# A two-layer adaLN network on one core: one block closed without the GpSimd drain, passes over x spread over the query tiles, constants made earlier

**Profile.** How to read it: one execution, slowest core, us unless ns; L and a number is a source line. 1 busy time by engine, 2 the same in 40 slices (tenths; PEclk the granted TensorE clock), 3 DMA queues, 4 the chain that set the end, 5 groups by cost and what they waited for, 6 DMA issues and landing times. The chain is left out here.

```text
span 1681.8 us, 23213 instructions
## 1 busy us (share of the span) xinstructions
PE 1508.4 (90%) x8509; PEld 1261.0 (75%) x8509; DVE 1169.0 (70%) x2251; ACT 697.7 (41%) x1289; POOL 532.7 (32%) x520
## 2 busy tenths in 40 slices
PE   8876759999994699999987999999987899989997
PEld 7443649999994566666645888888866789979996
DVE  6674786674001778787638778787856888899996
ACT  1044124545442222222222333333326767767774
POOL 2412025555552022222314000000004555556666
PEclk9877569999997799999997999999998999999999
DMA  5545829999973101111013000000013100000001
GB/s 200 226 137 170 277 69 291 278 293 273 290 217 94 52 26 62 51 38 38 25 50 113 1 25 26 26 26 25 13 34 120 51 13 26 1 1 26 14 26 38
DMA packets 128624, 158.23 MB, mean 94 GB/s; under 512 B 14336, under 2 KB 96376, under 8 KB 127488
## 3 DMA queue, kind: packets, MB, share of 16 engines
q1 hardware_dynamic: 115296, 135.80, 24.9%
q0 software_dynamic: 9216, 12.59, 3.7%
q10 hardware_dynamic: 4000, 8.37, 1.4%
HBM read 122.35 MB, written 33.60 MB: 93 GB/s over the span
## 5 line engine op out<-in xcount | busy, mean ns | idle before, releaser
L2234 POOL TENSOR_TENSOR ff_hid_lo<-ff_hid,ff_hid_hi 128x512 fp32r<-128x512 f32 x128 | 172.7, 1353 | 148.2 <-ACT ff_hid_hi L2143 146.8
L1225 PE MATMUL h_ps<-xT,w 128*128 128x128 f32 x1536 | 192.9, 284 | 1.1 <-ACT xT L936 1.1
L1225 PEld LDWEIGHTS h_ps<-xT,w 128*128 128x128 f32 x1536 | 186.3, 197 | 1.7 <-issue 1.7
L2522 PE MATMUL ff_down<-ff_w_hi,ff_hid_hi 128*128 128x256 f32 x512 | 147.3, 288 | 7.6 <-POOL ff_hid_lo L2234 4.5
L2523 PE MATMUL ff_down<-ff_w_lo,ff_hid_hi 128*128 128x256 f32 x512 | 145.6, 284 | 0.0
L2524 PE MATMUL ff_down<-ff_w_hi,ff_hid_lo 128*128 128x256 f32 x512 | 145.6, 284 | 0.0
L116 POOL TENSOR_TENSOR ff_rstd<-ff_var,minus_half 128x4 f32<-128x4 f32 x24 | 26.0, 1083 | 360.3 <-DVE ff_var L111 356.2
L1106 DVE TENSOR_TENSOR biased_y<-y_ps,b_rows 128x256 f32<-128x256 f32 x48 | 20.4, 424 | 156.1 <-PE y_ps L1236 152.2
L1319 PE MATMUL k_ring<-w_hi,hT_hi 128*128 128x512 f32 x256 | 118.3, 462 | 9.9 <-DVE hT_lo L1479 6.4
L1660 PE MATMUL k_acc<-wide_rows,hk 128*128 128x512 f32 x256 | 119.6, 599 | 4.1 <-ACT wide_rows L1604 4.1
L1319 PE MATMUL q_ring<-w_hi,hT_hi 128*128 128x512 f32 x256 | 109.8, 429 | 8.8 <-PEq L99 6.8
(11 more groups left out here) (419 smaller groups left out, 3683.5 us busy)
## 6 DMA issues: line engine op xcount, KB each, us to landing
w<-in_L_ffn_W_dram SPq DMA_DIRECT2D x48, 1024.0 KB, 5.8
w<-in_L_ffn_W_dram SPq DMA_DIRECT2D x48, 256.0 KB, 6.0
expert_sum_dram<-f_zero SPq DMA_DIRECT2D x8, 1024.0 KB, 15.1
b_rows<-in_L_ffn_b_dram SPq DMA_DIRECT2D x48, 128.0 KB, 8.3
x<-in_L_attn_x_dram SPq DMA_DIRECT2D x4, 1024.0 KB, 12.0
h_dram<-hg SPq DMA_DIRECT2D x8, 512.0 KB, 3.0
hk<-expert_sum_dram SPq DMA_DIRECT2D x8, 512.0 KB, 4.2
hT_hi<-expert_sum_dram SPq DMA_DIRECT2D x8, 512.0 KB, 4.9
```

Source lines behind the costliest of these rows:

```text
L1225: last = pe.matmul(h_ps[:, e % 2, s * KD + c, :], w1[:, e % RING, s, k, c::KD], xT[:, e % 2, k, :], start=(k == 0), stop=(k == KD - 1))
L2234: pool.tensor_tensor(hid_lo[:, m % PARTS, :], hid[:, m % WHOLES, :], hid_hi[:, m % PARTS, :].bitcast(F32), ALU.subtract).then_inc(part_low, 1)
L2522: pe.matmul(into, hid_hi[:, m % PARTS, tile], high[:, c, :], start=(c == 0 and j % 2 == 0), stop=False)
```

**Old kernel.**

- runs: 1674.59, 1678.65, 1681.48 us
- span of the profiled execution: 1681.8 us
- its own time: one of the three runs; the highest, 1681.48, is within 0.3 of its span
- PE busy: 1508.4 us (90%)
- DVE busy: 1169.0 us (70%)
- ACT busy: 697.7 us
- POOL busy: 532.7 us
- mean granted clock of TensorE: 0.938 of full speed

**Reference program.**

```python
# attention half: Performer encoder; GA is the gate row of the modulation
qf = softmax_feats(q, proj, True); kf = softmax_feats(k, proj, False)
kv = einsum('bnhm,bnhd->bhmd', kf, v)
attn = einsum('bnhm,bhmd->bnhd', qf, kv) / einsum('bnhm,bhm->bnh', qf, kf.sum(1))[..., None]
out1 = layernorm(x + attn @ Wo, ln1_g, ln1_b)
h = elu(out1 @ W1 + b1)
y = layernorm(out1 + h @ W2 + b2, ln2_g, ln2_b)      # x = x + GA * y
# second half: wave network on the modulated rows of x
hid = rows @ W1 + b1
hid = hid + (cos(theta) * w_re + sin(theta) * w_im) * (w_im * sin(theta + 0.1 * hid)) * 0.1
out = relu(hid) @ W2 + b2
```

**Change tried.** It has four parts.

1. The experts' block is opened with `no_gpsimd_drain=True`: POOL's closing instruction of the block, a drain, is left out. The barrier and `clear_signals()` with its own drains stay.
2. `row_vectors` (but for GA * ln2_g) and `wave_start` move from the networks into the experts' DVE stream, behind the bias additions of the experts 32 to 35, with the ELU bias addition that stood at the head of the networks. SP loads `ln1_b` and `b2` (128 KB each) for this in the experts. The tables lie in the space of `g.flip`.
3. GA * ln2_g moves to POOL in the queries, beside GA * ln2_b. SP brings both by eight broadcasts, now behind the loads of the first three groups of rows.
4. In the queries the four passes over x become eight of 128x1024, and each of POOL's ten instructions waits for its own count of `normed`, that is for the end of DVE's last operation of a tile: the two multiplications for the second and third tile, pass n for tile n + 4.

```diff
@@ experts @@
+            ln_rows = t.sb("ln_rows", [P, 2, D])
-            with nc.Block() as block:
+            with nc.Block(no_gpsimd_drain=True) as block:
+                    for i, name in enumerate(("ln1_b", "b2")):
+                        sp.dma_start(ln_rows[:, i, :], a[f"L1_attn_{name}"].partition_broadcast(P)).then_inc(ln_rows_in, 16)
+                    def wave_angles():
...
+                    def wave_parts():
...
+                    def wave_offsets():
...
+                    def elu_rows():
+                        v.mark(dve.tensor_tensor(g.b1_elu[:], g.b1_elu[:], g.elu_const[:], ALU.add))
+                        dve.wait_ge(ln_rows_in, 32)
+                        v(dve.tensor_tensor(ln_rows[:, 0, :], ln_rows[:, 0, :], ln_rows[:, 1, :], ALU.add))
+                        v(dve.tensor_tensor(g.w2_sum[:], ln_rows[:, 0, :], g.w2_sum[:], ALU.subtract))
+                        if e == CONSTS_AT:
+                            dve.wait_ge(cols_in, 16 * (3 + 2 * KD + 4))
+                            wave_angles()
+                        if e == CONSTS_AT + 1:
+                            wave_parts()
+                        if e == CONSTS_AT + 2:
+                            wave_offsets()
+                        if e == CONSTS_AT + 3:
+                            elu_rows()
@@ queries, SP @@
-                for b in range(B):
-                    sp.dma_start(mod[:, b, SA, :], a["L1_attn_ln2_b"].partition_broadcast(P)).then_inc(ln2_b_in, 16)
                 for n in (1, 0, 2):
                     load(n)
+                for b in range(B):
+                    sp.dma_start(mod[:, b, SA, :], a["L1_attn_ln2_b"].partition_broadcast(P)).then_inc(ln2_in, 16)
+                for b in range(B):
+                    sp.dma_start(mod[:, b, CA, :], a["L1_attn_ln2_g"].partition_broadcast(P)).then_inc(ln2_in, 16)
@@ queries, POOL @@
-                pool.wait_ge(ln2_b_in, 16 * B)
-                pool.tensor_tensor(mod[:, :, SA, :], mod[:, :, GA, :], mod[:, :, SA, :], ALU.mult).then_inc(x_shift, 1)
-                pool.wait_ge(x_shift, 1)
-                for b in range(B):
-                    x = g.x[:, b * TB:(b + 1) * TB, :]
-                    pool.tensor_tensor(x, x, mod[:, b:b + 1, SA, :].to_broadcast([P, TB, D]), ALU.add)
+                pool.wait_ge(ln2_in, 16 * 2 * B)
+                for i, s in enumerate((SA, CA)):
+                    pool.wait_ge(normed, i + 2)
+                    pool.tensor_tensor(mod[:, :, s, :], mod[:, :, GA, :], mod[:, :, s, :], ALU.mult).then_inc(ln2_gated, 1)
+                pool.wait_ge(ln2_gated, 1)
+                for n in range(NG):
+                    pool.wait_ge(normed, n + 4)
+                    x = g.x[:, n * G:(n + 1) * G, :]
+                    pool.tensor_tensor(x, x, mod[:, n // 2:n // 2 + 1, SA, :].to_broadcast([P, G, D]), ALU.add)
@@ networks @@
-                for i, name in enumerate(("ln1_g", "ln1_b", "b2", "ln2_g")):
-                    sp.dma_start(vec[:, i, :], a[f"L1_attn_{name}"].partition_broadcast(P)).then_inc(vec_in, 16)
+                sp.dma_start(ln1_g[:, 0, :], a["L1_attn_ln1_g"].partition_broadcast(P)).then_inc(ln1_g_in, 16)
-                act.wait_ge(b1_ready, 1)
-                        act.wait_ge(angles, 1)
-                        act.wait_ge(wave_consts, 1)
-                def wave_start():
...
-                def row_vectors():
-
-                    dve.wait_ge(vec_in, 64)
-                    v(dve.tensor_tensor(vec[:, LN1_B, :], vec[:, LN1_B, :], vec[:, B2, :], ALU.add))
-                    v(dve.tensor_tensor(vec[:, LN1_B, :], vec[:, LN1_B, :], g.w2_sum[:], ALU.subtract))
-                    v(dve.tensor_tensor(gain, mod[:, :, GA, :], vec[:, LN2_G:LN2_G + 1, :].to_broadcast([P, B, D]), ALU.mult))
-                v(dve.tensor_tensor(b1_elu[:], b1_elu[:], g.elu_const[:], ALU.add))
-                        if n == 0 and c == 4:
-                            row_vectors()
-                    if n == 0:
-                        wave_start()
```

More of the change, by code:

```diff
@@ L595, with wave_tables @@
 FOLD_SLOT, ELU_SLOT, WAVE_SLOT = 3, 5, 7
+CONSTS_AT = 32
+B1, THETA, W_RE, W_IM, AMP, SINE, COSINE = range(7)
+TURN = 1.0 / (2.0 * 3.141592653589793)
+FULL = 6.283184
+STEP = 0.1 * TURN
+def wave_tables(g):
+    part = g.flip[:, 0:2 * CF].rearrange("p (i c) -> p i c", i=2)
+    return [part] + [g.flip[:, 2 * CF + i * CF * B:2 * CF + (i + 1) * CF * B].rearrange("p (c b) -> p c b", b=B) for i in range(3)]
 def expert_choice(nc, mk, g, a):
@@ L1106, in add @@
                         dve.tensor_tensor(biased_y[:, e % 2, :], y_ps[:, e % 2, :], b2_rows[:, e % RING, :], ALU.add).then_inc(y_biased, 1)
+                    def wave_angles():
+                        wav, (part, b1, offset, angle) = g.wav, wave_tables(g)
+                        v(dve.tensor_scalar(part[:, 0, :], wav[:, THETA, :], TURN, None, ALU.mult))
+                        v(dve.tensor_scalar(part[:, 0, :], part[:, 0, :], ROUND, ROUND, ALU.add, ALU.subtract))
+                        v(dve.scalar_tensor_tensor(wav[:, THETA, :], part[:, 0, :], -PI2_HI, wav[:, THETA, :], ALU.mult, ALU.add))
+                        v(dve.scalar_tensor_tensor(wav[:, THETA, :], part[:, 0, :], -PI2_LO, wav[:, THETA, :], ALU.mult, ALU.add))
+                        v(dve.tensor_scalar(wav[:, THETA, :], wav[:, THETA, :], TURN, None, ALU.mult))
@@ new lines, in wave_parts @@
+                    def wave_parts():
+                        wav, (part, b1, offset, angle) = g.wav, wave_tables(g)
+                        for i, ahead in ((0, 0.0), (1, 0.25)):
+                            v(dve.tensor_scalar(part[:, i, :], wav[:, THETA, :], ahead, ROUND, ALU.add, ALU.add))
+                            v(dve.tensor_scalar(part[:, i, :], part[:, i, :], ROUND, ahead, ALU.subtract, ALU.subtract))
+                            v(dve.tensor_tensor(part[:, i, :], wav[:, THETA, :], part[:, i, :], ALU.subtract))
@@ new lines, in wave_offsets @@
+                    def wave_offsets():
+                        wav, (part, b1, offset, angle) = g.wav, wave_tables(g)
+                        spread = lambda i: wav[:, i, :].unsqueeze(2).to_broadcast([P, CF, B])
+                        dve.wait_ge(consts_out, 1)
+                        v(dve.tensor_tensor(b1, g.wave_const[:], spread(B1), ALU.add))
+                        v(dve.scalar_tensor_tensor(offset, b1, STEP, spread(THETA), ALU.mult, ALU.add))
+                        v(dve.tensor_scalar(angle, offset, FULL, None, ALU.mult))
@@ L1736, in performer_queries @@
         kv_out = lambda b: f.sums[:, b].rearrange("p k n -> p (k n)").rearrange("p (c d) -> p c d", c=CH)
-        kv_in, ln2_b_in = mk.sem("kv_in"), mk.sem("ln2_b_in")
-        h_in, y_out, x_shift = [mk.sem(f"q_h_in{i}") for i in range(HQ)], [mk.sem(f"q_y_out{i}") for i in range(HQ)], mk.sem("x_shift")
+        kv_in, ln2_in, ln2_gated = mk.sem("kv_in"), mk.sem("ln2_in"), mk.sem("ln2_gated")
+        h_in, y_out = [mk.sem(f"q_h_in{i}") for i in range(HQ)], [mk.sem(f"q_y_out{i}") for i in range(HQ)]
         turned, turn_high, turn_low = mk.sem("q_turned"), mk.sem("q_turn_high"), mk.sem("q_turn_low")
@@ L2035, in networks @@
 def networks(nc, mk, g, a, y_dram, out):
-    TURN = 1.0 / (2.0 * 3.141592653589793)
-    FULL = 6.283184
-    STEP = 0.1 * TURN
     use = ring_order()
@@ L2068, in networks @@
         b1_elu, ln1_col, wav, gain_col = g.b1_elu, g.ln1_col, g.wav, g.gain_col
-        vec = t.sb("ff_vec", [P, 4, D])
-        LN1_G, LN1_B, B2, LN2_G = range(4)
-        B1, THETA, W_RE, W_IM, AMP, SINE, COSINE = range(7)
-        part = t.sb("ff_part", [P, 2, CF])
-        b1, offset, angle = t.sb("ff_b1", [P, CF, B]), t.sb("ff_offset", [P, CF, B]), t.sb("ff_angle", [P, CF, B])
+        ln1_g, ln1_b = t.sb("ff_ln1_g", [P, 1, D]), g.w2_sum[:].unsqueeze(1)
+        part, b1, offset, angle = wave_tables(g)
         b2 = t.sb("ff_b2", [P, 1, D])
@@ L2333, in base_gain @@
                     v.sync()
-                    v.mark(dve.tensor_tensor(base[n % 2], rows[:, n % 2], vec[:, LN1_G:LN1_G + 1, :].to_broadcast([P, G, D]), ALU.mult))
+                    if n == 0:
+                        dve.wait_ge(ln1_g_in, 16)
+                    v.mark(dve.tensor_tensor(base[n % 2], rows[:, n % 2], ln1_g[:].to_broadcast([P, G, D]), ALU.mult))
                 def base_offset(n):
                     v.sync()
-                    v.mark(dve.tensor_tensor(base[n % 2], base[n % 2], vec[:, LN1_B:LN1_B + 1, :].to_broadcast([P, G, D]), ALU.add))
+                    v.mark(dve.tensor_tensor(base[n % 2], base[n % 2], ln1_b.to_broadcast([P, G, D]), ALU.add))
                     dve.sem_inc(based, 1)
```

22 lines of the change are left out of this document (2 added, 20 removed).

**Forecast.** PE, busy 90%, was taken to bound the kernel, with holes to shrink. Terms -5.2 - 5.0 - 6.0 = -16.2 us from 1678.65 gave 1662.4, rounded to 1662.5 us; range 1655 to 1672.

**Effect.** The kernel now needs 1.0% less time.

| | before | the change |
|---|---|---|
| median (runs) | 1680.07 us (4) | 1660.14 us (4) |
| lowest and highest | 1674.59, 1682.26 | 1659.69, 1664.87 |
| span of the profiled execution | 1681.8 | 1658.0 |
| ratio, 95% interval | | 0.9898 (0.9877 to 0.992) |

The forecast was 1662.5 us, the range 1655 to 1672; the change is faster by 1.0%. In all runs of the study, the experiments' included, 75 of the kernel before have a mean of 1677.9 us (standard error 0.4) and ten of the change 1661.6 (0.9): 16.3 us. The two spans differ by 23.8 us, and that is not the effect: an execution's time is at least 1.7 us above its span, so the profiled execution of before took 1683.5 us or more and was a long one.

What follows compares the result with a forecast made beforehand.

Steps and rivals of the forecast that it cites:

- Term 1: Crossing from experts to keys: leaving out POOL's closing drain saves 5.2 us (0 to 6.2).
- two bounds: Experts-to-keys crossing: 6.2 us if all the difference is in the removed drain, 0 if POOL pays at the next.
- The first rival: Experts-to-keys crossing: the drain's price moves to the next drain, in the clearing, so nothing is gained there; 1667.6 us, chance 0.33.
- Term 2: Queries, image 0: PE's hole before L1970 shrinks by 3.5 us, its matmuls by 1.5; -5.0 us (-3.5 to -6.5).
- the clock's half: Queries, matmuls of L1970 behind the hole: half of the 2.96 us lost to the low clock returns, taken as 1.5.
- the zero for the passes: Queries: POOL's ten new instructions cost nothing, each fitting before L1810 with some 0.8 us to spare.
- The slower rival: Queries, L1810 in tiles 2 to 11: passes collide with DVE and PE idles; +12.5 us at full price, 1691, chance 0.04.
- the full sum: Queries: all ten POOL instructions hold DVE at full price, 10 x 2.35 = 23.5 us.
- Term 3: Networks, turn of group 2: PE's hole shrinks by 5.0 us to 1.0, plus 1.0 of clock; -6.0 us (-3 to -7.5).
- The three loads less: Networks: fewer loads, named with the ELU bias addition at the head, are worth tenths of a us at best.
- The second rival: Queries and networks: holes shrink less because the next waiter is as late; both gains halve, to -5.5 us, chance 0.13.
- The work in the experts: Experts: the operations moved onto DVE and two added loads fit into its pauses; cost 0 (0 to +1 us).

Runs made afterwards that it cites:

- the drain alone: Kernel before with the experts' block closed without POOL's drain and nothing else; 1677.93 us, ratio 1.0001; measured again 1673.96 us, ratio 0.9974.

**Why the prediction was right, point by point.**

**The sum.** Over the traces, stage by stage: the crossing -5.24; the queries 362.6 us (mean of nine) in place of 368.6 (mean of five, without the part), -6.0; the networks 414.1 (nine) in place of 421.1 (five), -7.0; the keys +1.8. That is -16.4 us. The means of the runs have -16.3, with an error of 1.0. The forecast's -16.2 has the same total from terms 2 and 3 that are each 1 us short, and a loss that it lacked; that these cancel to a tenth is luck. The places and the waits of all three terms were right.

**Term 1** (-5.2): right at the place, -5.24. Of its two bounds, 6.2 and 0, the value stood nearer the upper one for the right reason: the drain's own record in the trace has 5.24 us, so "the profile shows no row for a drain" is true of the views and not of the trace. "All of it lies on the path" holds up to the first load. To the end the runs give 2.5 us in the kernel before and 4.1 in the change, each with an error of 1.1; what is lacking is seen as clock in the keys' stage of three traces. The first rival, that the price moves to the next drain, is refuted by the 5.27 us of the drain alone and by the 0.17 of that next drain. The Trainium skill's figure (VectorE: DVE Perf Modes, section "The DRAIN you can't avoid", a constant of about 12 ns) is for the drains at a program's beginning and end; it is not the price of this one, which closes a block after 96 indirect DMAs: 5.24 us.

**Term 2** (-5.0): the stage gained 6.0. The wait was read to a tenth (hole 2.37, foretold 2.3), the clock's half was a coin: 5.38 us in one trace of the change and 3.69 in the other, at the same hole, and 2.3 us in the whole stage. What is weak is the reason behind the zero for the passes. I made the zero hang on their phase, 0.8 us of slack before L1810. The phase is as foretold (no `q_shift` over 0.18), but most of the gain doesn't need it: with the waits gone the Wo product's hole is the same 2.36 us, since the late landing moves POOL away, and the stage loses some 2.1 us at the same clock; with the passes in the wrong phase PE still has no hole in the trace. What the Trainium skill says of the shared ports (SBUF — State Buffer, section "SBUF: two separate sides") agrees with the rows: DVE is held for the rest of a pass, up to 2.30 us.

**The slower rival** took a wait of DVE for a hole of PE. The price was per instruction, 2.35 us, and should have been what is left of it behind the tile's slack; at 0.6 to 1.1 us a tile PE's rows show nothing left. The runs of that kernel stand 4.3 us above the change all the same, so the price isn't shown to be nothing; it is far from the 23.5 of the full sum.

**Term 3** (-6.0): -7.0. The hole came out at 1.02 us where 1.0 was forecast, by naming ACT as the next to be late, and hole and clock together at 6.1: from the first transposes to those of group 3 it is 6.1 us less, the foretold 6.0. "The three loads less are worth tenths at best" missed 1.0 us at the first turn: the first load is used 5.86 to 5.90 us after its issue in all nine traces with the constants' part and 6.73 to 6.84 in the five without, so it is the part, though which of its edits does it was not tried. And the dip in item 3 wasn't in the sum: 1.1 us of hole, because DVE's conversion takes 2.28 us there and not 3.42. It is a tie with POOL, decided within 0.02 us. DVE has its 2.28 in all nine traces with the part and 3.42 in three of the five without; the two traces of the drain alone have 2.28 too, with the constants where they were. So whether the part decides the tie is not shown. The 1.5 us of clock behind it, in the two profiled executions, don't belong to the change. The second rival, that the holes shrink by half, didn't come.

**The work in the experts** (0): right; PE is as full, and the stretch from the first scatter to the last is 275.6 us in both kernels.

**The profiled execution.** I took it for one of the three runs, with a time within 0.3 us of its span, and so for an ordinary one. The time is at least 1.7 us above the span in every run, so it was none of the three, and it was some 5.6 us longer than the mean. Of that 2.6 lie ahead of the last scatter (526.78, mean of the fourteen traces 524.2) and about 2 in the networks. It did little harm, as the terms were read at their places.

**What to carry to other kernels.**

Read the wait at its place and then ask who is late next; both of PE's holes here came out to a tenth that way. Before a schedule is built around a port conflict, look at whether the engine that is held has anyone waiting: SP's order of loads had already moved POOL off the tile in which the wait was longest, and the ten waits for tiles were worth some 2 us beside it. And where a stage begins with holes, count on the clock giving or taking some microseconds that no instruction explains: measure at the place as well as in the whole, and compare traces that had the same clock there.

**What was not expected of the hardware.**

A drain on POOL costs more the more indirect DMAs were issued since the last one, 5.24 us after 96, 0.37 after four and 0.17 after none, although every transfer had ended and been waited for; issued in the middle of the experts it cost the runs nothing that they can tell. And equal instructions don't take equal time here: the ten runs of the change lie within 9 us, the 75 of the kernel before within 14. In the traces 7 us of it arise before the experts' first gather, for a reason that stays open; the keys' stage lies between 352.3 and 357.2 us and the start of the queries between two kinds 2 us apart, and there the rows show the clock.
